# Bringing x and B to token order by DRAM, 32x32 blocks and VectorE instead of TensorE

## The edit

Each tile of B and x is stored to DRAM when its SiLU is done. Per chunk four loads, one for every 32 partitions, bring it back as 32x32 blocks (runs of 32 floats) with the blocks placed as in the transposed tile, and VectorE transposes within the blocks. B and x share one landing buffer. The loads for the first chunk of a unit come in two parts (B and two x tiles; the last two x tiles). The tanh of the convolved tiles and the masked product are written to PSUM, so that a PSUM bank of a projection is free for the next only after SiLU. The table of dt moves to the PSUM bank that the transpositions held. Projection tile 6 moves to an earlier place in the third chunk; in the fourth, VectorE forms the next matrix after its projection work. The landing buffer's space comes from the output weights' staging, which is halved and loaded in pieces.

```diff
-SLOTS = [([0], [1]), ([2, 3], [4]), ([5], [6, 7]), ([8], [9])]
+SLOTS = [([0], [1]), ([2, 3], [4]), ([5, 6], [7]), ([8], [9])]
+BY_TOKEN = [0, 2, 4, 5, 6]
+NBT = len(BY_TOKEN)
+EARLY = 3
...
+    xs_dram = nc.dram_tensor("xs_dram", [NU * NBT, P, L], F32, kind="Internal").ap()
+    xs_blocks = xs_dram.rearrange("(u k) (i b) (c j a) -> u c j b k i a", k=NBT, i=4, c=NC, j=4)
...
-            if TILES[n][0]:
-                wait(eng, taps, u * NCONV + tiles_up_to(n + 1, True))
-            else:
-                wait(eng, xc_done, u * NTILE + n + 1)
+            wait(eng, xc_done, u * NTILE + n + 1)
...
+            def store_x(u, b, k):
+
+                n = BY_TOKEN[k]
+                sp.wait_ge(xc_done, u * NTILE + n + 1)
+                sp.dma_start(xs_dram[u * NBT + k], xc[:, b, TILES[n][1], :]).then_inc(s_xs[k], 16)
+
+            def load_x_blocks(u, c, q, part):
+
+                ks = range(NBT) if c > 0 else range(EARLY) if part == 0 else range(EARLY, NBT)
+                for k in ks:
+                    sp.wait_ge(s_xs[k], (u + 1) * 16)
+                wait(sp, xt_done, q)
+                for j in range(4):
+                    sp.dma_start(land[j * 32:(j + 1) * 32, ks[0]:ks[-1] + 1, :].rearrange("p k i -> p (k i)").rearrange(
+                        "p (k i a) -> p k i a", i=4, a=32), xs_blocks[u, c, j, :, ks[0]:ks[-1] + 1]).then_inc(s_land[part], 16)
...
             def body(g):
                 for b, c, u, q, more, gn, bn in steps(g):
+                    if more:
+                        if c == 1:
+                            store_x(u + 1, bn, 0)
+                        if c == 2:
+                            store_x(u + 1, bn, 1)
+                        if c == NC - 1:
+                            load_x_blocks(u + 1, 0, q + 1, 1)
                     if c < NC - 2:
                         load_cum(g, b, c + 2, u, q + 2)
                         load_ecum(g, b, c + 2, u)
+                        load_x_blocks(u, c + 2, q + 2, 0)
                     elif more:
                         load_cum(gn, bn, c + 2 - NC, u + 1, q + 2)
                         load_ecum(gn, bn, c + 2 - NC, u + 1)
+                        if c == 2:
+                            store_x(u + 1, bn, 2)
+                            load_x_blocks(u + 1, 0, q + 2, 0)
+                            for k in range(EARLY, NBT):
+                                store_x(u + 1, bn, k)
+                        else:
+                            load_x_blocks(u + 1, 1, q + 2, 0)
...
                 nc.tensor.matmul(B_S[:, 0:Q], xc[:, b, 0, s], xc[:, b, 1, s], start=True, stop=True)
-                nc.tensor.transpose(B_S[:, Q:2 * Q], xc[:, b, 0, s], ident).then_inc(st_done, 1)
-                wait(pe, xdt_done, q)
-                for k in range(CT):
-                    last = nc.tensor.transpose(B_XT[:, k * P:(k + 1) * P], xc[:, b, 2 + k, s], ident)
-                last.then_inc(xt_done, 1)
...
-                    nc.scalar.activation(th[:], acc[:, TILES[n][1] % 2, :], ACT.Tanh, scale=0.5).then_inc(th_done, 1)
+                    nc.scalar.activation(bank[BANKS[n]][:], acc[:, TILES[n][1] % 2, :], ACT.Tanh, scale=0.5).then_inc(th_done, 1)
...
-                    nc.vector.scalar_tensor_tensor(out=xc[:, b, k, :], in0=th[:], scalar=1.0, in1=acc[:, k % 2, :],
+                    nc.vector.scalar_tensor_tensor(out=xc[:, b, k, :], in0=bank[BANKS[n]][:], scalar=1.0, in1=acc[:, k % 2, :],
...
-                nc.vector.tensor_tensor(smask[:], B_S[:, 0:Q], mask4, ALU.mult).then_inc(sm_done, 1)
-                nc.vector.tensor_copy(btok[:], B_S[:, Q:2 * Q]).then_inc(bt_done, 1)
-                dve.wait_ge(xt_done, q + 1)
+                wait(dve, yl_done, q)
+                nc.vector.tensor_tensor(smask, B_S[:, 0:Q], mask4, ALU.mult).then_inc(sm_done, 1)
+                dve.wait_ge(s_land[0], (q + 1) * 64)
+                nc.vector.transpose(btok[:], land[:, 0, :]).then_inc(bt_done, 1)
+                dve.wait_ge(s_land[1], (u + 1) * 64)
                 wait(dve, yd_done, q)
                 wait(dve, xw_done, nd)
-                nc.vector.tensor_tensor(xdt[:], B_XT[:].rearrange("p (h d) -> p h d", h=HG),
-                                        tab[:, u, DT, c, :].unsqueeze(2).broadcast_to([P, HG, HD]), ALU.mult
+                nc.vector.transpose(xdt[:].rearrange("p h d -> p (h d)"), land[:, 1:NBT, :].rearrange("p k i -> p (k i)")
+                                    ).then_inc(xt_done, 1)
+                dve.wait_ge(xt_done, q + 1)
+                nc.vector.tensor_tensor(xdt[:], xdt[:], dt_tab[:, u, c, :].unsqueeze(2).broadcast_to([P, HG, HD]), ALU.mult
                                         ).then_inc(xdt_done, 1)
...
-                        nc.vector.tensor_tensor(ecum[:, c % 2, :, :], B_YO[:].rearrange("p (k i) -> p k i", k=CT),
-                                                ecum[:, c % 2, :, :], ALU.mult).then_inc(t1_done, 1)
+                        yo = B_YO[:].rearrange("p (k i) -> p k i", k=CT)
+                        nc.vector.tensor_tensor(yo, yo, ecum[:, c % 2, :, :], ALU.mult).then_inc(t1_done, 1)
...
-                    if nxt := following(b, c, u, more):
+                    nxt = following(b, c, u, more)
+                    if nxt and c < NC - 1:
                         matrix(*nxt, q + 1)
...
                     slot(SLOTS[c][0] if more else [], bn, u + 1)
+                    if nxt and c == NC - 1:
+                        matrix(*nxt, q + 1)
```

More of the change, by code:

```diff
@@ L33 @@
 NU = NB * NG
-DT, WE, CUM, DEC = range(4)
+WE, CUM, DEC = range(3)
 TILES = [(True, 0), (True, 1), (True, 2), (False, 0), (True, 3), (True, 4), (True, 5), (False, 1), (False, 2), (False, 3)]
@@ L119, in mixer_and_ffn @@
         w_lo = sb("w_lo", [P, NTILE, KT, P], F32R, mix)
-        wo_raw = sb("wo_raw", [P, CT, DM], F32, mix)
+        wo_raw = sb("wo_raw", [P, 2, DM], F32, mix)
         wo_hi = sb("wo_hi", [P, 2, CT, DM], F32R, mix)
@@ L130, in mixer_and_ffn @@
         ecum = sb("ecum", [P, 2, CT, Q], F32, mix)
-        smask = sb("smask", [P, Q], F32, mix)
+        land = sb("land", [P, NBT, Q], F32, mix)
         btok = sb("btok", [P, NS], F32, mix)
@@ L141, in mixer_and_ffn @@
         hdec = sb("hdec", [P, HG, HD], F32, mix)
-        tab = sb("tab", [P, NU, 4, NC, HG], F32, mix)
+        tab = sb("tab", [P, NU, 3, NC, HG], F32, mix)
         par = sb("par", [P, NG, NPAR], F32, mix)
@@ L163, in mixer_and_ffn @@
         bank = [pair[i // 2][:, i % 2 * DM:(i % 2 + 1) * DM] for i in range(8)]
-        B_OP, B_XT, B_S, B_YD, B_YO = bank[3:8]
+        B_OP, B_DT, B_S, B_YD, B_YO = bank[3:8]
+        dt_tab = B_DT.rearrange("p (u c h) -> p u c h", u=NU, c=NC)
+        smask = B_YD[:, 0:Q]
         s_x = [sem(f"s_x{t}") for t in range(NT)]
@@ L170, in mixer_and_ffn @@
         s_first = [sem(f"s_first{n}") for n in range(2, NTILE)]
-        s_woraw = sem("s_woraw")
+        s_woraw = [sem(f"s_woraw{i}") for i in range(CT)]
+        s_xs = [sem(f"s_xs{k}") for k in range(NBT)]
+        s_land = [sem(f"s_land{i}") for i in range(2)]
         s_cumb = [sem(f"s_cumb{i}") for i in range(2)]
@@ L244, in scale_of, with wo_piece, wo_landed, wo_sem @@
             return f_sc[:, PARTS[p][0], m, k:k + 1]
+        def wo_piece(g, k):
+            if isinstance(g, int) and g == 0 and k > 1:
+                return gate[:, 1, k, :]
+            return wo_raw[:, k % 2, :]
+        def wo_landed(g, k):
+            return 16 if isinstance(g, int) and g == 0 else (2 * g + k // 2) * 16
+        def wo_sem(g, k):
+            return s_woraw[k if isinstance(g, int) and g == 0 else k % 2]
         def following(b, c, u, more):
@@ L391, in load_w, with load_wo @@
                 sp.dma_start(w_raw[:, n % 2, :], win[g, :, n, :]).then_inc(s_raw[n % 2], 16)
-            def load_wo(g):
-                wait(sp, wo_lo_done, g * CT)
-                sp.dma_start(wo_raw[:], wo[g]).then_inc(s_woraw, 16)
+            def load_wo(g, pieces):
+                for k in pieces:
+                    first = isinstance(g, int) and g == 0
+                    wait(sp, wo_lo_done, 0 if first else g * CT + k - 1)
+                    if first and k > 1:
+                        sp.wait_ge(w_lo_done, k + 3)
+                    sp.dma_start(wo_piece(g, k), wo[g, :, k, :]).then_inc(s_woraw[k if first else k % 2], 16)
+            def store_x(u, b, k):
[10 more added lines that the diff above has]
+                        "p (k i a) -> p k i a", i=4, a=32), xs_blocks[u, c, j, :, ks[0]:ks[-1] + 1]).then_inc(s_land[part], 16)
             def load_cum(g, b, c, u, q):
@@ L415, in _ @@
                     sp.dma_start(oacc[:, n + 4, :], x[(n + 4) * P:(n + 5) * P, :]).then_inc(s_x[n + 4], 16)
-            load_wo(0)
+            load_wo(0, range(CT))
+            store_x(0, 0, 0)
             sp.wait_ge(pre_dve, 10)
@@ L427, in _ @@
             load_ecum(0, 0, 1, 0)
+            for k in range(1, EARLY):
+                store_x(0, 0, k)
+            load_x_blocks(0, 0, 0, 0)
```

(47 more changed lines are left out.)

## What the kernel has to compute

```python
proj = jnp.einsum('bld,pd->blp', hidden_states, in_proj_w)
...
for k in range(K):
    conv = conv + pad[:, k:k + L, :] * conv_weight[:, k]
xBC = jax.nn.silu(conv)            # x, B and C
...
def step(state, inp):
    dA_t, dtx_t, B_t, C_t = inp
    state = state * dA_t[..., None, None] + dtx_t[..., None] * B_t[:, :, None, :]
    y_t = jnp.einsum('bhpn,bhn->bhp', state, C_t)
...
y = jnp.moveaxis(ys, 0, 1) + x * D[None, None, :, None]
```

## The kernel as it stood

| | |
|---|---|
| median of 3 runs | 1088.41 us |
| profiled execution, its span | 1085.38 us, 1083.6 us |
| busy in the span: PE, DVE, ACT, POOL | 95%, 84%, 62%, 75% |
| chain that ended last: PE, DVE, POOL | 83%, 7%, 6% |
| one unit, 400.94 to 452.92 us: PE, DVE, ACT, POOL busy | 51.98, 43.26, 33.88, 41.80 us |
| its chunk from 452.92 to 467.69 us: PE, DVE busy | 14.77, 13.75 us |
| its chunk from 467.69 to 478.95 us: PE, DVE busy | 11.26, 8.40 us |
| 800 to 870 us (the last unit): PE, DVE busy | 64.59, 64.04 of 70 us |

### Its profile

One profiled execution on the slowest core, in us unless ns is written; L12 is line 12 of the kernel. 1 busy time (PEld: TensorE's weight loads), 2 busy tenths in 40 slices (PEclk: granted clock), 3 DMA queues, 4 the chain that ended last, 5 costly groups with the idle time before them and its releaser, 6 DMA issues.

```text
span 1083.6 us, 17554 instructions
## 1 busy us (share of the span) xinstructions
PE 1028.7 (95%) x5576; PEld 835.3 (77%) x5576; DVE 910.6 (84%) x1347; ACT 674.8 (62%) x1269; POOL 813.4 (75%) x685
## 2 busy tenths in 40 slices
PE   5889999999999999999999999999999879999893
PEld 4668888888888888888888888888888657777573
DVE  6878888878788888888887978888888998888997
ACT  3766665756575657666675666666655537887543
POOL 5268877787687868786868687688774966999776
PEclk9999999999999999999999999999999999999998
DMA  6142324332433244333323232523232411212112
GB/s 243 59 117 80 97 59 127 85 82 69 118 88 78 80 116 106 82 80 113 98 69 116 69 109 58 136 74 102 60 88 60 111 59 40 77 59 78 59 40 78
DMA packets 114075, 95.36 MB, mean 88 GB/s; under 512 B 5312, under 2 KB 95552, under 8 KB 112960
## 3 DMA queue, kind: packets, MB, share of 16 engines
q1 hardware_dynamic: 113984, 94.24, 31.4%
HBM read 91.60 MB, written 2.62 MB: 87 GB/s over the span
## 4 chain that ended last, share of the span: by engine, by line
PE 83%; DVE 7%; POOL 6%; issue 2%; ACT 1%; DMA 0%; SPq 0%; DVEq 0%; POOLq 0%; ACTq 0%
PE pair L485 18%; PE pair L487 18%; PE pair L486 17%; PE pair L601 6%; PE pair L676 5%; PE pair L609 5%; PE pair L677 4%; PE pair L618 4%; PE pair L585 2%; DVE acc L1195 1%; PE pair L581 1%; DVE d_acc L1465 1%; POOL ln_rs L999 1%; DVE ln_st L1162 1%; PE pair L695 1%
## 5 line engine op out<-in xcount | busy, mean ns | idle before, releaser
L485 PE MATMUL pair<-xT_hi,w_hi 128*128 128x512 f32 x640 | 255.7, 400 | 2.0 <-DVE gate L1206 2.0
L1195 DVE SCALAR_TENSOR_TENSOR acc<-pair,par,acc 128x511 f32<-128x511 f32 (+2 forms) x288 | 215.0, 747 | 44.4 <-ACT acc L776 37.6
L487 PE MATMUL pair<-xT_hi,w_lo 128*128 128x512 f32 x640 | 250.1, 391 | 0.0
L486 PE MATMUL pair<-xT_lo,w_hi 128*128 128x512 f32 x640 | 249.0, 389 | 0.0
L809 ACT ACTIVATE cumb<-cumb,tab 128x128 f32<-128x128 f32 x512 | 156.0, 391 | 0.0
L1068 POOL TENSOR_TENSOR zbuf<-ybuf,gate 128x512 f32<-128x512 f32 x64 | 83.0, 1297 | 89.1 <-DVE ybuf L1354 89.1
L487 PEld LDWEIGHTS pair<-xT_hi,w_lo 128*128 128x128 f32 x640 | 120.1, 188 | 26.4
L485 PEld LDWEIGHTS pair<-xT_hi,w_hi 128*128 128x128 f32 x640 | 120.3, 188 | 25.6 <-issue 2.8
L486 PEld LDWEIGHTS pair<-xT_lo,w_hi 128*128 128x128 f32 x640 | 120.5, 188 | 23.5
L1082 POOL TENSOR_TENSOR z_lo<-zbuf,z_hi 128x512 fp32r<-128x512 f32 x64 | 83.0, 1297 | 64.2 <-ACT z_hi L885 64.1
L787 ACT ACTIVATE th<-acc 128x512 f32<-128x512 f32 x96 | 59.9, 624 | 108.3 <-DVE acc L1195 106.4
(11 more groups left out here) (150 smaller groups left out, 2330.6 us busy)
## 6 DMA issues: line engine op xcount, KB each, us to landing
cumb<-cum_dram SPq DMA_DIRECT2D x64, 512.0 KB, 5.6
w_raw<-in_win SPq DMA_DIRECT2D x72, 256.0 KB, 3.1
ecum<-ecum_dram SPq DMA_DIRECT2D x96, 128.0 KB, 3.5
wo_raw<-in_wo SPq DMA_DIRECT2D x8, 1024.0 KB, 9.5
f_q<-in_gu_q SPq DMA_DIRECT2D x14, 512.0 KB, 3.5
f_q<-in_dn_q SPq DMA_DIRECT2D x14, 256.0 KB, 2.6
oacc<-in_x SPq DMA_DIRECT2D x8, 256.0 KB, 5.4
xin<-in_x SPq DMA_DIRECT2D x8, 256.0 KB, 4.1
```

What stands on the lines that cost most here:

```text
L485: nc.tensor.matmul(o, l_hi, r_hi, start=first, stop=False)
L486: nc.tensor.matmul(o, l_hi, r_lo, start=False, stop=False)
L487: return nc.tensor.matmul(o, l_lo, r_hi, start=False, stop=final)
L1195: last = nc.vector.scalar_tensor_tensor(out=acc[:, k % 2, d:L], in0=bank[BANKS[n]][:, 0:L - d], scalar=par[:, u // NB, p0 + TAPS - 1 - d:p ...
```

## On the chip

New time over old: 1.0623, so slower.

The changed kernel took 1155.23 us (median; 1155.17 to 1157.1) beside 1088.14 us of the kernel before: ratio 1.0623, 95% interval 1.0598 to 1.0648. The profiled execution took 1155.24 us, its span 1153.1 us.

A forecast was written before the change was run, and what follows sets the result against it. TensorE was taken to set the pace between about 70 and 800 us. 30 us of gain from its removed transpositions, less about 5 us of stalls, gave 1,062 us, range 1,050 to 1,084.

The forecast's parts named there:

- some stalls for the transfers: Block loads landing late at chunk 0 to 1 and before the next unit: 0 to 1 us per unit, about 5 us.
- a check of VectorE's work: Per unit: transpositions add about 2.6 us, PSUM operands save 2.3 us; VectorE stays near 43 us, under TensorE's 49.9 us.
- The gain of 34 us for TensorE: Five transpositions per chunk leave TensorE: 2.1 us per 52 us unit, sixteen units; first and last return little.
- The strongest way to the other side: Packets cost 60 ns or more, loads miss chunks at both tight places, TensorE waits 3 us per unit: about 1,105 us; slower 0.12.

## Looking back

### Why the prediction was wrong

The forecast was 1,062 us, a gain; the kernel took 1155.2 us, 67 us more than the kernel before.

**The main cause is the new place of projection tile 6, not the transposition.** The change also moves tile 6 from the second into the first half of the third chunk, so that its block is stored sooner. ScalarE works in program order. Ahead of the next group's weight splits (the high halves of the projection weights; GpSimd then forms the low halves) and of z's high half it now has the tanh of tile 5 and the first pass over tile 6, and the tanh must wait for VectorE's convolution of tile 5. ScalarE stands idle 4.5 us, GpSimd 8.2 us behind it, and the low half of tile 8's weights is ready 3.8 us after TensorE wants it. In the other unit of the group GpSimd's sum of squares, late behind the low halves, holds TensorE 1.9 us. With tile 6 put back the changed kernel took 1090.7 us; moved alone in the kernel before, it made that kernel 62.6 us slower (1149.5 beside 1086.9 us); with tile 6 left early but the splits put ahead of it on ScalarE and GpSimd the changed kernel took 1088.0 us.

**The step that failed: the forecast put the move of tile 6 at nothing, without a reason.** Its sum was TensorE's saved work less some stalls for the transfers, beside a check of VectorE's work; the move stands in the diff but in no term, neither in the forecast nor in the way to the other side. The runs showed 62.6 to 67.3 us in its place. No engine does more work by it: the order of two other engines that work in program order, with little slack to TensorE (over 2 us in the kernel before), set the time.

**The clock added to the price.** The waits of a group add up to 6.6 us (3.81 + 1.92 + 0.83), 46 us in the seven groups that show them. After the longest of them the granted clock is 0.50 (1.2 GHz) for about 6 us, and a product takes 0.43 us instead of 0.23, which loses an estimated 3 us more; after the two of the other unit it is 0.50 as well. Nothing in the prediction allowed for it; in the kernel before the clock is 1.00 from 70 to 800 us.

**The gain of 34 us for TensorE, of which the forecast kept 30, was too large.** It gave each of sixteen units 2.1 us, the transpositions' share of a chain that is all TensorE. With the transpositions left out of the kernel before, and nothing in their place, the time fell by 19.4 us. The term took every engine but TensorE as having slack; at a unit of 50.6 us, where 49.9 had been forecast, the output projection already waits 0.5 us for VectorE's state. (30 us less 5 from 1088.4 us is 1,063, not 1,062; the slip is of no account.)

**The strongest way to the other side named the right direction and the wrong cause.** It had the short transfers slow enough, at 60 ns a packet or more, to miss the chunk. They are not: the added packets took 17 ns on the mean, and with the stores and block loads left out the changed kernel still took 1139.2 us. Their real cost is 16.0 us as the change stands and 9.5 us with tile 6 back, where about 5 us of stalls had been allowed for. VectorE waits 8.8 us for landing blocks in the whole changed kernel, with no more than 2.7 us at once; which other waits make up the cost was not followed.

**What was right.** VectorE's transposition of 128x512 took 0.675 us against 0.6 to 0.7 forecast, that of B 0.30 us, and the SiLU product fell from 1.07 to 0.69 us as forecast. The Trainium skill's page SBUF — State Buffer, section Who interferes with whom, says that a VectorE instruction with two SBUF inputs contends with a GpSimd instruction that reads SBUF, and one with at most one SBUF input, outside the 2-port modes, does not. The trace agrees: with one operand moved to PSUM the product lost 0.38 us, and all 96 of its executions now take 0.68 to 0.70 us where they had taken 0.68 to 1.54. GpSimd's own 128x256 sum fell from 1.04 to 0.74 us, though not by the operands alone: with nothing but tile 6 moved it took 0.82 us.

```profile
L1073 POOL TENSOR_TENSOR ysq<-ysq 128x256 f32<-128x256 f32 x33 | 34.3, 1040 | 4.1 <-ACT ysq L871 4.1
```

```profile
L1129 POOL TENSOR_TENSOR ysq<-ysq 128x256 f32<-128x256 f32 x31 | 22.9, 737 | 5.3 <-ACT ysq L927 5.3
```

**Why the change gains nothing even with its order mended.** The scan's products (first and last start) in the kernel before and in the changed kernel with tile 6 back and the transfers left out:

```profile
L601 PE MATMUL pair<-cumb,xdt x1024: 272/273/421, 64.4 to 875.5; 128*64 128x128 f32 x171
```

```profile
L642 PE MATMUL pair<-cumb,xdt x1024: 272/273/477, 74.6 to 868.5; 128*64 128x128 f32 x171
```

From the first to the last of them 17.2 us are gained (793.9 us beside 811.1); but the first starts 10.2 us later, and what follows the last is 1.8 us longer by the spans (1078.4 and 1083.6 us). That leaves 5.2 us of gain, and the transfers take 9.5: some 4 us slower, and 3.8 us were measured (1090.68 beside 1086.92). For the late start the changed kernel's trace has two reasons, which were not tried one by one: TensorE waits four times, 7.9 us in total, for SiLU of the tile whose PSUM bank it needs next, since the bank is now held until SiLU is done, and VectorE waits 2.7 us for the first blocks to land.

### What to carry to other kernels

When a diff moves a step in a shared schedule, write down for each engine what stands behind that step in its program order, and how early each of those results is before TensorE needs it; a move that leaves all amounts of work alone can cost more than the work that the change removes. Where TensorE is busy without a gap, a wait of some microseconds can cost more than its length, because the clock can fall after it: here 3.8 us cost an estimated 3 us more. A share of an all-TensorE chain promises too much once the next engine is close behind (34 us here, 19.4 us returned): run the kernel with that work left out before building its replacement.

### What was not expected of the hardware

Short packets are cheap here. The queue's packet time rose from 0.314 x 1083.6 x 16 = 5,444 us to 0.464 x 1153.1 x 16 = 8,561 us, for 183,936 packets more (297,920 less 113,984), 170,624 of them under 512 bytes: 17 ns each on average, against 43 ns per packet, most of them of 512 bytes to 2 KB, in a unit of the kernel before. A block load of 80 KB landed after a median of 3.1 us, where 6 to 8 us had been expected. The Trainium skill's page DMA: Bandwidth & Descriptors, section Why small descriptors are slow (HBM only), puts a fixed overhead on each packet. No run here shows that overhead by itself; the 17 ns hold overhead and data together.

VectorE transposes 32x32 blocks of float32 at the pace of its plain two-operand operations: 0.675 us for 128x512, beside 0.69 us for the SiLU product of the same size.

One idle stretch of 3.8 us was followed by about 6 us at half the clock, although TensorE was then busy without a gap; from 514 to 520 us the granted clock is 0.92 on the mean again. In the kernel with the weight splits ahead of tile 6 TensorE waits 14 times for the mask product from 100 to 800 us, at most 1.9 us and once a unit, and the granted clock of that stretch is 1.00.
